# Eight staging places for the first weights, and a scatter-add that skips spare slots

### What does this kernel compute?

```python
# cross attention over heads at each token, gated residual
Q, K, V = ln(x) @ Wq.T + bq, ctx @ Wk.T + bk, ctx @ Wv.T + bv    # 4096 tokens, D = 1024
score = einsum('bshd,bsgd->bshg', Q, K)                          # heads against heads
x = x + tanh(g_xattn) * (einsum('bshg,bsgd->bshd', softmax(score), V) @ Wo.T + bo)
# shared expert and routed experts: E = 64, TOPK = 6, CAP = 512, H = 128
xf = ln(x); scores = sigmoid(xf @ w_gate); idx = top_k(scores, 6); w = scores[idx] / sum
pos = place of this choice among its expert's choices; valid = pos < CAP
x_disp[expert, pos] = xf[token]                                  # choices beyond CAP dropped
h = silu(x_disp @ w_up[:, :H]) * (x_disp @ w_up[:, H:]); out_r = h @ w_down
x = x + tanh(g_ffn) * (shared(xf) + sum over choices of w * out_r)
```

### What was edited?

The first block's weights go through eight staging places, four as before and four in the second halves of the qk_hi and qk_lo buffers, which block 1 is the first to use. A load waits for the split of the chunk eight before it, where it waited for the one four before. The load of the first x tile is requested after chunk 7 and no longer after chunk 6. In the expert stage the scatter-add is bounded at N - 1 and leaves rows beyond that out, so the output has no CAP rows behind it; their clearing, its zeros and the waits for it are gone. All addresses of other buffers stay.

```diff
-    stage_w = late
+    spare_qk = [part[:, 1].rearrange("p a t h -> p (a t h)").bitcast(F32).rearrange("p (a d) -> p a d", a=2) for part in qk]
+    def stage_w(m):
+        return late[:, m % 8, :] if m % 8 < 4 else spare_qk[m % 8 // 2 - 2][:, m % 2, :]
...
-    w_landed = [sem(f"w_landed{i}") for i in range(4)]
+    w_landed = [sem(f"w_landed{i}") for i in range(8)]
...
-                if m >= 4 and m - 4 in ON_POOL:
-                    sp.wait_ge(w_lo_pool, by_pool(m - 3))
-                elif m >= 4:
-                    sp.wait_ge(w_lo_made, by_dve(m - 3))
+                if m >= 8 and m - 8 in ON_POOL:
+                    sp.wait_ge(w_lo_pool, by_pool(m - 7))
+                elif m >= 8:
+                    sp.wait_ge(w_lo_made, by_dve(m - 7))
                 c = unit_at(Step(0), m)
-                sp.dma_start(stage_w[:, m % 4, :], w_qkv[c * P:(c + 1) * P, :]).then_inc(w_landed[m % 4], 16)
+                sp.dma_start(stage_w(m), w_qkv[c * P:(c + 1) * P, :]).then_inc(w_landed[m % 8], 16)
...
-                if m == 6:
+                if m == KC - 1:
                     load_x(Step(0))
...
-            sp.wait_ge(zeros_made, 1)
-            sp.dma_start(out[N:N + CAP, :].rearrange("(p a) d -> p a d", p=P),
-                         zeros[:].unsqueeze(1).broadcast_to([P, TPE, D])).then_inc(spare_cleared, 16)
...
-            pool.memset(zeros[:], 0.0).then_inc(zeros_made, 1)
...
-                dve.wait_ge(spare_cleared, 16)
...
-                pool.wait_ge(routed["spare_cleared"], 16)
...
-                    in_=outs[:, k, :], in_offset=None, bounds_check=N + CAP - 1, oob_is_err=True,
+                    in_=outs[:, k, :], in_offset=None, bounds_check=N - 1, oob_is_err=False,
                     compute_op=ALU.add).then_inc(rows_added[k], 16)
...
-    out = nc.dram_tensor("out", (N + CAP, D), F32, kind="ExternalOutput").ap()
+    out = nc.dram_tensor("out", (N, D), F32, kind="ExternalOutput").ap()
```

More of the change, by code:

```diff
@@ L490, in split_w @@
             pool.wait_ge(w_hi_made, m + 1)
-            pool.tensor_scalar(stage_w[:, m % 4, :], stage_w[:, m % 4, :], SCALE, None, ALU.mult
+            pool.tensor_scalar(stage_w(m), stage_w(m), SCALE, None, ALU.mult
                                ).then_inc(w_scaled, 1)
             pool.wait_ge(w_scaled, by_pool(m + 1))
-            pool.tensor_tensor(w_lo[c // KC][:, c % KC, :], stage_w[:, m % 4, :], w_hi[c // KC][:, c % KC, :],
+            pool.tensor_tensor(w_lo[c // KC][:, c % KC, :], stage_w(m), w_hi[c // KC][:, c % KC, :],
                                ALU.subtract).then_inc(w_lo_pool, 1)
@@ L542, in split_w @@
         def split_w(m):
-            act.wait_ge(w_landed[m % 4], 16 * (m // 4 + 1))
+            act.wait_ge(w_landed[m % 8], 16 * (m // 8 + 1))
             c = unit_at(Step(0), m)
-            act.activation(w_hi[c // KC][:, c % KC, :], stage_w[:, m % 4, :], ACT.Copy, scale=SCALE
+            act.activation(w_hi[c // KC][:, c % KC, :], stage_w(m), ACT.Copy, scale=SCALE
                            ).then_inc(w_hi_made, 1)
@@ L550, in split_wo @@
             act.wait_ge(projected, (NBLK - 1) * UNITS + KC)
-            act.wait_ge(w_landed[m % 4], 16 * ((CHUNKS + m) // 4 + 1))
+            act.wait_ge(w_landed[m % 4], 16 * (CHUNKS // 8 + m // 4 + 1))
             act.activation(wq_wo[0][:, m, :], stage_wo[m % 4], ACT.Copy, scale=SCALE).then_inc(wo_hi_made, 1)
@@ L719, in split_w @@
             c = unit_at(Step(0), m)
-            dve.scalar_tensor_tensor(w_lo[c // KC][:, c % KC, :], stage_w[:, m % 4, :], SCALE,
+            dve.scalar_tensor_tensor(w_lo[c // KC][:, c % KC, :], stage_w(m), SCALE,
                                      w_hi[c // KC][:, c % KC, :], ALU.mult, ALU.subtract
@@ L1022, in routing_phase @@
     stage_w = sb("stage_w", [P, 4, D], F32)
-    zeros = sb("zeros", [P, D], F32)
+    place_at[0] += D * BYTES[F32]
     y_held = nc.alloc_sbuf_tensor_at("y_held", [P, HELD - 2, D], F32, offset=place_at[0] - 5 * 4 * D)
@@ L1090, in routing_phase @@
     table_cleared = sem("table_cleared")
-    zeros_made = sem("zeros_made")
-    spare_cleared = sem("spare_cleared")
     x_landed = [sem(f"x_landed{i}") for i in range(2)]
@@ L1745, in routing_phase @@
     made = {"o_made": o_made, "y_made": y_made, "y_turned": y_turned, "rows_stored": rows_stored,
-            "out_stored": out_stored, "held_stored": held_stored, "spare_cleared": spare_cleared,
+            "out_stored": out_stored, "held_stored": held_stored,
             "scattered": scattered, "result_made": result_made}
@@ L2262 @@
             for n, v in arrays.items()]
-    out = nc.dram_tensor("out", (N + CAP, D), F32, kind="ExternalOutput").ap()
+    out = nc.dram_tensor("out", (N, D), F32, kind="ExternalOutput").ap()
     gated_cross_attention_and_moe(nc, *args, out)
     r = run_bass_kernel_spmd(nc, [arrays], core_ids=[0])
-    return r.results[0]["out"][:N].reshape(4, N // 4, D)
+    return r.results[0]["out"].reshape(4, N // 4, D)
```

### What did one profiled run look like?

One profiled execution on the slowest core, in us unless ns is written; L12 is line 12 of the kernel. 1 busy time (PEld: TensorE's weight loads), 2 busy tenths in 40 slices (PEclk: granted clock), 3 DMA queues, 4 the chain that ended last, 5 costly groups with the idle time before them and its releaser, 6 DMA issues.

```text
span 3114.1 us, 62714 instructions
## 1 busy us (share of the span) xinstructions
PE 2979.9 (96%) x21264; PEld 1809.4 (58%) x21264; DVE 2197.3 (71%) x3798; ACT 1351.0 (43%) x2189; POOL 1400.2 (45%) x1326
## 2 busy tenths in 40 slices
PE   6999999999999996999999899999999999999996
PEld 5677777777777763444444445555555555555552
DVE  6677767777777777777777766666666665666663
ACT  5444444444444444111111125555555555555552
POOL 4222222222222213455555645666666665666663
PEclk9999999999999998999999999999999999999998
DMA  6333333433333336444444459999999999999996
GB/s 223 86 89 85 87 89 103 106 83 86 89 86 89 86 96 203 133 136 136 136 136 136 130 166 247 269 280 272 267 276 272 268 279 255 276 284 272 287 277 129
DMA packets 429405, 545.46 MB, mean 175 GB/s; under 512 B 226248, under 2 KB 324552, under 8 KB 429233
## 3 DMA queue, kind: packets, MB, share of 16 engines
q1 hardware_dynamic: 349360, 308.07, 33.2%
q0 software_dynamic: 79872, 235.06, 32.1%
HBM read 340.27 MB, written 203.88 MB: 175 GB/s over the span
## 4 chain that ended last, share of the span: by engine, by line
PE 80%; DVE 10%; issue 5%; DMA 2%; POOL 1%; ACT 1%; DVEq 0%; SPq 0%; POOLq 0%; ACTq 0%
PE eturn_ps L2130 7%; PE proj_ps L867 4%; PE proj_ps L869 4%; PE proj_ps L868 4%; PE proj_ps L913 4%; PE v_ps L2141 3%; PE v_ps L2140 3%; PE v_ps L2139 3%; PE g_ps L2140 3%; PE g_ps L2141 3%; PE g_ps L2139 3%; PE edown_ps L2158 3%; PE edown_ps L2157 3%; PE edown_ps L2156 3%; PE proj_ps L914 3%
## 5 line engine op out<-in xcount | busy, mean ns | idle before, releaser
L1926 POOL DMA_INDIRECT out<-outs,target x256 | 402.2, 1571 | 308.1 <-ACT outs L2017 248.0
L2040 DVE TENSOR_TENSOR ext_lo<-eturn_ps,ext_hi 128x1024 f16<-128x1024 f32 x254 | 311.1, 1225 | 262.3 <-ACT ext_hi L1977 259.3
L1892 POOL DMA_INDIRECT rows<-rows_dram,index x256 | 354.4, 1384 | 118.7 <-POOL index L1888 59.9
L1977 ACT ACTIVATE ext_hi<-eturn_ps 128x1024 f16<-128x1024 f32 x254 | 259.9, 1023 | 216.2 <-PE eturn_ps L2130 216.2
L867 PE MATMUL proj_ps<-ct_hi,wk_wv_hi 128*128 128x256 f16 x1024 | 282.2, 276 | 20.8 <-DVE wk_wv_lo L720 9.5
L867 PE MATMUL proj_ps<-xt,wq_wo_hi 128*128 128x256 f16 x1024 | 279.4, 273 | 4.0 <-DVE whole L696 3.1
L868 PE MATMUL proj_ps<-ct_lo,wk_wv_hi 128*128 128x256 f16 x1024 | 281.9, 275 | 0.0
L869 PE MATMUL proj_ps<-ct_hi,wk_wv_lo 128*128 128x256 f16 x1024 | 281.8, 275 | 0.0
L869 PE MATMUL proj_ps<-xt,wq_wo_lo 128*128 128x256 f16 x1024 | 279.1, 273 | 0.0
L868 PE MATMUL proj_ps<-xt,wq_wo_hi 128*128 128x256 f16 x1024 | 279.1, 273 | 0.0
L2017 ACT ACTIVATE outs<-edown_ps,weight 128x512 f32<-128x512 f32 x256 | 175.9, 687 | 236.7 <-PE edown_ps L2158 222.9
(11 more groups left out here) (206 smaller groups left out, 7308.8 us busy)
## 6 DMA issues: line engine op xcount, KB each, us to landing
ew_in<-w_up SPq DMA_DIRECT2D x64, 1024.0 KB, 7.7
ew_in<-w_down SPq DMA_DIRECT2D x64, 512.0 KB, 8.3
x_in<-x SPq DMA_DIRECT2D x16, 1024.0 KB, 6.1
v_dram<-vt SPq DMA_DIRECT2D x64, 256.0 KB, 2.1
late<-v_dram SPq DMA_DIRECT2D x32, 512.0 KB, 7.5
attn_dram<-attn SPq DMA_DIRECT2D x64, 256.0 KB, 2.1
a_in<-attn_dram SPq DMA_DIRECT2D x32, 512.0 KB, 4.1
rx_in<-x SPq DMA_DIRECT2D x32, 512.0 KB, 4.4
```

The costliest lines, as they stand in the source:

```text
L1892: pool.indirect_dma_start(out=rows[par][:, k, :], out_offset=None, in_=rows_dram, in_offset=bass.IndirectOffsetOnAxis(ap=index[:, par, k:k ...
L1926: pool.indirect_dma_start(out=out, out_offset=bass.IndirectOffsetOnAxis(ap=target[:, k:k + 1], axis=0), in_=outs[:, k, :], in_offset=None, ...
L1977: act.activation(xt_hi[e.base % 2][:, :, k * P:(k + 1) * P], turned_ps(e, k), ACT.Copy).then_inc(xt_hi_made, 1)
L2040: dve.tensor_tensor(xt_lo[e.base % 2][:, :, cols], turned_ps(e, k), xt_hi[e.base % 2][:, :, cols], ALU.subtract).then_inc(xt_lo_made, 1)
```

### How fast was the old version?

| | |
|---|---|
| profiled execution | 3115.78 us, span 3114.1 us |
| TensorE busy | 2979.9 us (96%) |
| VectorE, ScalarE, GpSimd busy | 2197.3, 1351.0, 1400.2 us |
| DMA, mean over the span | 175 GB/s, 340.27 MB read, 203.88 MB written |
| DMA in the stretch 2000 to 3100 us | 266 GB/s, all 16 engines busy |
| TensorE waits listed from 1860 us to the end | 6.1 us for ext_lo, 5.2 us for outs, 0.9 us issue |
| scatter-add DMAs (L1926) | 256, median 1561 ns of GpSimd, 7.9 us to landing (6.0 to 12.0) |
| clearing of the spare rows (L1217) | one DMA at 1207.9 us, 9.3 us to landing; memset before it 962 ns |

### Faster or slower?

Change in run time: -0.31%.

The changed kernel takes 3100.41 us (median of 9 runs, 3096.82 to 3102.35); the kernel before, on the same chips, 3108.38 us (9 runs, 3107.14 to 3113.08). The ratio is 0.9969 with a 95% interval of 0.996 to 0.9979: 6.5 to 12.4 us faster.

The account below looks back on a forecast made before the run. The prediction took late weights holding up the projection banks in the opening and the landings of the last adds as the limits. Gains of 5 + 3 + 1 = 9 us gave 3103 us, range 3094 to 3109.

Parts of the forecast that it names:

- the relief: Expert stage: skipped spare rows cut a quarter of scatter traffic, mostly off the path as TensorE waits only some 12 us.
- the tail: End of the kernel: the last experts' adds land sooner with spare rows skipped, 3 us gained.
- two landings: End of the kernel: the last expert's adds wait for those before, then the last add must land; 1 to 2 us each.
- a landing has a fixed part: End of the kernel: part of each add's landing time does not shrink, so only 1 to 2 us is taken from each.
- a quarter of the rows gone: Scatter-adds: at least 8192 spare rows of 4 KB are skipped, a quarter of the traffic.
- the opening: First block: eight staging places bring weights sooner and free projection banks about 5 us earlier; 5 us, perhaps 7.
- the pace of the first chunks: Opening weight stream: chunks split some 1.3 us apart, putting chunk 7 near 17 us and chunk 9 near 22.
- the disturbance: Opening: VectorE and GpSimd slow each other, taking something off the 5 us; no size given.
- its own 20 us for GpSimd's end: Opening: GpSimd still splits weight chunk 4 until about 20 us, and TensorE waits for it as before.
- the clearing: Clearing of the spare output rows: 9.3 us of transfer off the waits that matter, so removing it gives 0 to 1 us.
- the sum of 9 us: Whole kernel: 5 us from the opening, 3 from the end and 1 from the clearing, giving 3103 us.

### Why the total was right and its parts were not

**The main cause of the gain is the end of the kernel: the last three experts' output rows land sooner when the spare ones among them are not moved, 565 of 1536.** With the skip in experts 61 to 63 alone the kernel took 3100.48 us against 3108.78 (ratio 0.998, 0.9967 to 0.9994), with the skip in all 64 it took 3099.54, and the full change took 3100.41 against 3108.38. From the high part of the last expert's hidden values to the end it takes 42.0, 40.7 and 41.4 us in the three profiled kernels that write all slots, and 33.6, 33.2, 32.5 and 32.6 us in the four that leave out just the spare ones there.

**Right: in the expert stage the relief is off the path.** The forecast read TensorE's waits of 12 us in all as a stage bound by TensorE. Experts pass every 19.04 and 19.13 us in turn with and without the skip, though it takes 33.6 MB (235.06 less 201.48) out of the queue. The 7.4 us by which the step from expert 39 to 40 was longer in the profile before came with one late weight load; a kernel that also writes all slots waited 1.17 us there in place of 6.92.

**Wrong in size: the tail, 3 us forecast, about 8 measured.** The forecast took two landings, 1 to 2 us off each, on the ground that a landing has a fixed part, and a quarter of the rows gone. Three of its steps were too small.

- It counted two landings where three followed each other in the kernel before: expert 61's adds held up 62's, 62's held up 63's, and 63's had to land before the end. They gave 2.1, 2.1 and 4.1 us; the first had not been counted.
- The last batch moved 272 rows of 512, so nearly half of its rows went and not a quarter. At some 17 ns a row the 112 rows more are 1.9 us.
- A landing is mostly rows: the last add landed after 8.6, 4.5 and 2.7 us with 512, 272 and 154 rows of its batch moved, and from one expert's last add to the next one's first it took 10.86, 8.74 and 4.68 us with 512, 384 and 164.

What stays fixed is a stretch behind the landing, the 7.6 us from there to the end of the span, the same with 512, 272 and 154 rows; what fills it is not shown. GpSimd's 1.54 us per add stayed, as forecast.

**Wrong in size: the opening, 5 us forecast, 3.1 in the profile and 1.2 to 3.4 in the time.** The forecast hung the freeing of the first projection bank on weight chunk 7, which it took for 17 us from the pace of the first chunks, 1.3 us each. In the kernel before that was so: VectorE waited for chunk 7's high part there. The forecast knew that GpSimd splits chunk 4 and let only TensorE wait for that. This step failed: with eight places the bank hangs on chunk 4 and GpSimd.

GpSimd's subtraction for chunk 4 ended at 21.48 us. VectorE's low part of chunk 7, begun at 19.6, took 2.99 us in place of 1.22 and ended 1.07 us after it, and from the statistics over the norms and the mask it was then 9.57 us to the bank at 32.05. In all eight profiled kernels the low part that VectorE had under way beside this subtraction ended 1.07 to 1.09 us after it, whether it took 1.57 us or 3.01. The Trainium skill, "SBUF — State Buffer", section "SBUF: two separate sides", says that VectorE with two SBUF inputs and GpSimd take one port pair in turns, each for a whole instruction; these ends agree with it. The forecast named the disturbance and put no number on it. With its own 20 us for GpSimd's end these figures give a bank at some 30.6 us (an estimate), 3 us earlier than 33.53 and not 5.

Chunk 4 itself came late: its high part started at 14.60 us, where it was 13.02 with four places. With an 8 KB bias and a broadcast of two gains moved from ahead of it to behind the x tile it started at 12.61 us, chunk 7 at 16.44 as the pace of 1.3 us wants (18.48 otherwise), and the bank was freed at 30.04 us and not at 32.05. Why these two loads hold up chunk 4 with eight places, and hardly with four, is not shown, nor how much of it is that chunk 4 is then asked for at 3.84 us and not at 5.00. The x tile, which landed 14.0 us after its request at 7.06, near 21.1, was waited for in neither kernel; but the 5 us of the forecast needed its statistics to begin at 19, and by then it was not there.

The bank came 1.48 us earlier for 5 forecast, yet block 1 began 3.08 us earlier. The rest fits the weights that no longer ran late behind it: before, ScalarE waited 1.34 us for a load before its split at 41.25 us, and after there is no such wait; no run tests this alone. Eight staging places with all slots written and no clearing took 3107.03 us against 3108.78 for the kernel before (ratio 0.9996, 0.9987 to 1.0005, so 1.2 us). That is on average 3.4 us less than the same kernel with four places (interval 0.7 to 6.1 us).

**Where the 3 us of the opening went in the profiled pair** is seen, and its cause not tested. They were still there at the last of the 16 attention blocks (3.46 us) and were 0.94 us when routing was under way. The windows of the two kernels in between (busy time by engine, then the granted clock); before:

```profile
1190.00:1200.00 10.00, 3.47 (x37) 1.70 (x35) 7.81 (x12) 5.02 (x8) 8.81 (x13) 0.81 0.71 144
1200.00:1210.00 10.00, 2.93 (x8) 1.06 (x9) 7.18 (x11) 2.11 (x2) 1.77 (x5) 0.50 0.73 200
```

and after:

```profile
1190.00:1200.00 10.00, 0.08 (x4) 0.00 (x0) 6.98 (x8) 4.58 (x7) 6.52 (x12) 0.65 1.05 263
1200.00:1210.00 10.00, 5.50 (x14) 1.95 (x15) 8.14 (x13) 1.83 (x4) 1.80 (x3) 0.50 0.47 140
```

In the order of the figures behind the stretch these are TensorE, its weight loads, VectorE, ScalarE, GpSimd; then the clock as a share of 2.4 GHz, DMA's share and GB/s. TensorE reached its wait for the weights and for y earlier, fell to half of its 2.4 GHz earlier (0.65 in the first row is 7.0 us at half clock, 0.81 is 3.8), and then worked its first matmuls of the stage at that clock. The stretch 1730 to 1740 us has 0.83 before and 0.66 after in the same way. That this half clock ate the gain is an argument from two executions. All eight profiles show how far such stretches go. The context split of block 15, the last of the attention stage, starts at 1105.3 to 1106.4 us with four staging places and at 1101.1 to 1103.0 with eight, clearly apart. The high part of expert 0's hidden values (h_hi) comes at 1868.5, 1867.9, 1873.0 and 1872.6 us with four and at 1869.8, 1869.4, 1866.6 and 1866.8 with eight. There the two sets overlap, with means 2.3 us apart: a gain of 3 us lies inside the spread of 5 us and is in part still there.

**Right: the clearing is worth nothing.** Without it the kernel took 3111.49 us, ratio 1.0007 (0.9998 to 1.0016); the forecast had 0 to 1 us.

So the sum of 9 us was met by luck, by two errors of opposite sign: 2 to 4 us too much for the opening and about 5 too little for the tail. The starting point was off as well: 9 us had been taken from 3112.35 us, and nine runs of the same kernel gave 3108.38.

### What carries over to other kernels?

When a queue is full for a long stage but the compute engine hardly waits, thinning its traffic pays only where the engine has stopped, so find the chain behind the last matmul, count every landing in it, and price a landing by the rows that its own batch moves. A load that is asked for earlier can come later: here 512 KB asked for at 5.00 us came 1.6 us later than when asked for at 9.24, and moving two small loads behind the bulk brought it back. When an early piece of work on one engine is sped up, follow it through the slower engine that works on its neighbour; here VectorE's work ended with GpSimd's and not with its own load. Before a difference of two profiles is explained, mark the same instructions in both and look for a single event or a few microseconds at half clock; a third kernel's profile may lack them.

### What did the runs show of the hardware that was not expected?

A row that an indirect DMA leaves out still has its packet, under 512 B, and costs GpSimd the same 1.54 us per 128 rows, but the batch lands some 17 ns sooner for it (4.1 us for 240 rows). Adding rows into DRAM ran at 180 to 230 GB/s with all engines busy in the last batch of 2.10 MB, where the weight loads of the opening ran at 402 GB/s (6 to 9 us, kernel before). Behind the last landing 7.6 us pass before the span ends, whatever the batch moved.

Two loads of 9 KB in all cost the weight stream 2 us with eight staging places. The DMA view of the kernel after, 9 to 12 us:

```profile
DMA packets 532, 0.95 MB, mean 316 GB/s; under 512 B 303, under 2 KB 303, under 8 KB 532
```

and of the kernel with the small loads behind x, the same 3 us:

```profile
DMA packets 342, 1.23 MB, mean 410 GB/s; under 512 B 42, under 2 KB 42, under 8 KB 342
```

The Trainium skill, "DMA: Bandwidth & Descriptors", section "Specifications", gives 512 B as the least transfer that runs at line rate; these rows agree, with 261 more packets under that size and 94 GB/s less. But small packets are not all of it: the kernel before has 320 of them in the same 3 us and moves 376 GB/s. What the rest hangs on is not shown.
